# Branching over the general program after the stores have landed, with ScalarE issuing the last one

### What is the reference?

```python
x = x + 0.5 * ffn(layernorm(x))       # ffn: (silu(x Wg^T) * (x Wu^T)) Wd^T, hidden 768, int weights / 127
x = x + attention(layernorm(x))       # one head of 256, rotary q and k, softmax over 512 keys
x = x + 0.5 * ffn(layernorm(x))       # the same ffn weights
```

### Which lines change?

Two things. The compute engines wait for the stores' semaphore ahead of their branch over the general program, where before only the general program began with that wait. And the last of the four stores is issued by ScalarE, as its last step, where before SyncE issued all four.

```diff
@@ steps of "scalar"
-    hidden_hi 27, tanh 29, hidden_hi 28, hidden_hi 29
+    hidden_hi 27, tanh 29, hidden_hi 28, hidden_hi 29, last_store
@@ both_runs (ScalarE, VectorE, GpSimd, TensorE)
             eng.wait_ge(out_taken, OUTS[("flag",)] + 1)
             wide = eng.value_load(wide_flag[0:1, 0:1], min_val=0, max_val=1)
+            eng.wait_ge(stored, 16 * len(STORES))
             eng.br_lt(wide, 1, on_true=f"{name}_done", on_false=f"{name}_general").branch_hint(at_start)
             with nc.body(f"{name}_general"):
-
-                eng.wait_ge(stored, 16 * len(STORES))
                 program(1)
             nc.switch_bb(f"{name}_done")
@@ SyncE
-                for b, (start, stop) in STORES:
+                for b, (start, stop) in STORES[:-1]:
@@ ScalarE
+                def last_store():
+                    b, (start, stop) = STORES[-1]
+                    wait(out_taken, OUTS["down", BATCHES + b, stop - 1] + 1, len(OUTS))
+                    finished = out[b].rearrange("(p t) d -> p t d", t=TILES)
+                    act.dma_start(finished[:, start:stop], resid[:, b, start:stop]).then_inc(stored, 16)
```

More of the change, by code:

```diff
@@ L539, in weight_check @@
                     nc.scalar.activation(scratch, weights, ACT.Square, accum_out=squares[:, n:n + 1]).then_inc(squared, 1)
-                does = {"gate_up_weight_hi": gate_up_weight_hi, "down_weight_hi": down_weight_hi,
+                def last_store():
[3 more added lines that the diff above has]
+                    act.dma_start(finished[:, start:stop], resid[:, b, start:stop]).then_inc(stored, 16)
+                does = {"last_store": last_store, "gate_up_weight_hi": gate_up_weight_hi, "down_weight_hi": down_weight_hi,
                         "qkv_weight_hi": qkv_weight_hi, "weight_check": weight_check, "normalise": normalise, "norm_hi": norm_hi, "tanh": tanh, "hidden_hi": hidden_hi,
```

### What does the profiler show before the change?

One profiled execution on the slowest core, in us unless ns is written; L12 is line 12 of the kernel. 1 busy time (PEld: TensorE's weight loads), 2 busy tenths in 40 slices (PEclk: granted clock), 3 DMA queues, 4 the chain that ended last, 5 costly groups with the idle time before them and its releaser, 6 DMA issues.

```text
span 134.7 us, 2303 instructions; the slowest of 8 cores (132.8 to 134.7 us)
## 1 busy us (share of the span) xinstructions
PE 125.0 (93%) x794; PEld 110.7 (82%) x794; DVE 99.6 (74%) x249; ACT 70.3 (52%) x139; POOL 67.2 (50%) x77
## 2 busy tenths in 40 slices
PE   5998998899999999999997989999999999999950
PEld 5996866799888899779787878888899999999940
DVE  0859999576887967988896886868979188797520
ACT  3066899975798034154541184637366234876300
POOL 2402295859799759805426339313358002578400
PEclk9999999999999999999999999999999999999998
DMA  3899940000000000000000000000000002100031
GB/s 127 196 263 392 308 155 7 0 0 0 0 2 0 5 0 0 0 5 0 0 0 0 2 0 5 0 0 0 0 0 0 5 0 107 49 5 2 0 121 45
DMA packets 3181, 6.07 MB, mean 45 GB/s; under 512 B 608, under 2 KB 992, under 8 KB 3168
## 3 DMA queue, kind: packets, MB, share of 16 engines
q1 hardware_dynamic: 3168, 5.90, 13.9%
HBM read 4.85 MB, written 1.05 MB: 44 GB/s over the span
## 4 chain that ended last, share of the span: by engine, by line

## 5 line engine op out<-in xcount | busy, mean ns | idle before, releaser
L409 POOL TENSOR_TENSOR hid_lo<-hid,hid_hi 128x512 fp32r<-128x512 f32 (+1 forms) x30 | 31.8, 1076 | 20.3 <-ACT hid_hi L491 20.3
L397 POOL TENSOR_TENSOR rstd<-var_eps,minus_half 128x2 f32<-128x2 f32 x12 | 9.4, 785 | 30.4 <-DVE var_eps L581 30.4
L611 DVE SCALAR_TENSOR_TENSOR gated<-gated,gate_ps 128x512 f32<-128x512 f32 (+1 forms) x30 | 17.3, 578 | 5.4 <-ACT gated L482 5.0
L482 ACT ACTIVATE gated<-gate_ps 128x512 f32<-128x512 f32 (+1 forms) x30 | 15.3, 508 | 11.6 <-PE gate_ps L707 11.3
L620 DVE TENSOR_TENSOR hid<-gated,up_ps 128x512 f32<-128x512 f32 (+1 forms) x30 | 17.4, 579 | 0.8
L707 PE MATMUL gate_ps<-xt_hi,gate_up_hi 128*128 128x512 f32 (+1 forms) x62 | 16.9, 355 | 0.0
L491 ACT ACTIVATE hid_hi<-hid 128x512 fp32r<-128x512 f32 (+1 forms) x30 | 15.9, 541 | 1.4 <-DVE hid L620 1.1
L707 PE MATMUL gate_ps<-xt_lo,gate_up_hi 128*128 128x512 f32 (+1 forms) x62 | 16.4, 345 | 0.0
L707 PE MATMUL up_ps<-xt_hi,gate_up_hi 128*128 128x512 f32 (+1 forms) x62 | 16.3, 344 | 0.0
L707 PE MATMUL up_ps<-xt_lo,gate_up_hi 128*128 128x512 f32 (+1 forms) x62 | 16.3, 344 | 0.0
L707 PEld LDWEIGHTS gate_ps<-xt_lo,gate_up_hi 128*128 128x128 f32 x62 | 10.6, 188 | 1.8 <-DVE xt_lo L604 0.2
(11 more groups left out here) (130 smaller groups left out, 330.1 us busy)
## 6 DMA issues: line engine op xcount, KB each, us to landing
gate_up_int<-gate_up SPq DMA_DIRECT2D x6, 256.0 KB, 7.5
resid<-x SPq DMA_DIRECT2D x4, 256.0 KB, 5.0
turned_qk<-down SPq DMA_DIRECT2D x1, 768.0 KB, 9.4
cross<-qkv SPq DMA_DIRECT2D x2, 256.0 KB, 9.3
rope_sb<-rope SPq DMA_DIRECT2D x1, 512.0 KB, 9.1
out<-resid SPq DMA_DIRECT2D x1, 512.0 KB, 2.8
prob<-qkv SPq DMA_DIRECT2D x1, 256.0 KB, 9.9
out<-resid SPq DMA_DIRECT2D x1, 256.0 KB, 2.7
```

The lines of the kernel that those rows point to most:

```text
L397: nc.gpsimd.tensor_tensor(rstd[:, half], var_eps[:, half], minus_half[:], ALU.pow).then_inc(rstd_ready, 1)
L409: nc.gpsimd.tensor_tensor(hid_tile(hid_lo, m), hid[:, m % 3, tokens], hid_tile(hid_hi, m).bitcast(F32), ALU.subtract).then_inc(hid_lo_read ...
L482: nc.scalar.activation(gated[:, m % 2, tokens], gate_ps[m % 2][:, tokens], ACT.Tanh, scale=0.5 * WEIGHT_SCALE).then_inc(tanh_ready, 1)
L611: nc.vector.scalar_tensor_tensor(gated[:, m % 2, tokens], gated[:, m % 2, tokens], 1.0, gate_ps[m % 2][:, tokens], ALU.add, ALU.mult).then ...
```

### How fast was the old version?

| what, on core 7 unless it says otherwise | us |
|---|---|
| profiled execution | 136.51 |
| span of the profile, slowest core (the eight: 132.8 to 134.7) | 134.7 |
| PE busy | 125.0 |
| VectorE's last addition ends | 130.36 |
| last store issued by SyncE, its engine free before it | 130.4 |
| SyncE waits for the stores' landing | 2.0 |
| SyncE's branch begins | 134.3 |
| SyncE's drain, after which all engines meet at a barrier | 134.5 |
| branches of ScalarE, GpSimd, TensorE, VectorE begin | 127.2, 127.7, 128.7, 130.7 |

### What was predicted before the run?

The change was taken to act only on the tail: last issue 131.1 + landing 2.1 + end 0.7 = 133.9, plus 0.4, less 0.3, gives 134.0 us, 0.7 less than now; from median 136.67 that made 135.9 us, range 134.8 to 136.9.

### Faster or slower?

The edit saved 0.63% of the run time.

The change makes the kernel a little faster: 135.61 us against 136.50 us, medians of 20 runs each, ratio 0.9937 (95% interval 0.9920 to 0.9954). One of the 20 runs after took 147.3 us, with cores of one die at a lower granted clock (down to 0.83), and the ratio leaves it out. The profiled execution took 135.49 us, with spans of 132.6 to 133.7 us on the eight cores, where before they reached from 132.8 to 134.7.

What follows compares the result with a forecast made beforehand.

Steps and rivals of the forecast that it cites:

- both packets: Instruction-queue packets at 129 to 131 and 131 to 132.5 us, taking 1.3 and 1.5 us of one DMA engine.
- the long issue of the last store: SyncE's issue of the fourth store on core 7, at 130.4 us, taking 1.08 us against 0.56 on core 0.
- 0.3 us from a shorter issue: At the last store, given to ScalarE: no queueing behind the third store shortens the issue, 0.3 us less in the sum.
- The price: At the kernel's end: the compute engines' branches now stand on the path after the landing, 0.4 us more.
- The way to slower: At the kernel's end: the late branch waits 1.5 us for a fetch, stores landing as before, 138.2 us; slower by over 2%: 0.03.
- The sum: Tail of the slowest core: 131.1 + 2.1 + 0.7 = 133.9 us, plus 0.4, less 0.3, gives 134.0.
- the core that computes longest: Core 5, taken as the slowest once landings are 2.1 us everywhere; its last issue begins at 131.1 us.
- 0.7 us for wait, branch and barrier: After the last landing on the slowest core: 0.7 us to the end, before the 0.4 for late branches.

### Why was the prediction right, and where a step of it failed?

The prediction said 135.9 us, 0.8 less than before; the change took the kernel from 136.50 to 135.61 us, ratio 0.9937 (0.9920 to 0.9954), 0.9 us less.

- **The main cause, now shown.** Before, early branches of TensorE and VectorE set off instruction fetches that delayed the last store, on the slowest core to a landing of 3.9 us where it takes about 2.1 undisturbed. The change took these fetches out of the way, and that is its gain. With TensorE's branch alone moved behind the landing, and all else as before, the last two stores landed within 2.2 us on every core and the kernel took 135.60 us, ratio 0.9920 (0.9889 to 0.9951): all of the gain. The Trainium skill, page Runtime: NRT & Kernel Launch, section Instruction fetch mechanics, says that a sequencer fetches its own instructions in blocks of 16 KiB over a DMA queue of its own, and that a taken branch breaks the sequential prefetch. The trace agrees for TensorE: 1.2 us after its branch comes one packet of 16 KB on its instruction queue, and it goes from that place when the branch is moved. VectorE's packet is of 8 KB, half of such a block.

- **The step that failed: which fetch.** The prediction named "probably" instruction fetching and saw both packets, but tied only the one at 132 us to a branch, VectorE's, and put the long issue of the last store down to queueing behind the third. VectorE's fetch alone does no harm: with TensorE's branch late and VectorE's early it still took 1.4 us of a DMA engine at 131.9 us, and the store landed in 2.1. Queueing behind the third store makes the issue 0.43 us and not 0.33; the rest was TensorE's fetch. It takes two steps. TensorE's fetch, 1.3 us of a DMA engine from 129.9 us on, goes with a fourth issue on SyncE of 0.56 to 1.08 us, where it is 0.43 without it, and that issue ends 0.3 to 0.4 us after the fetch on all eight cores. Only a store so delayed still has packets to move when VectorE's fetch comes: on the slowest core its last nine packets of 144 start at 133.4 us, when that fetch ends. With VectorE's branch alone moved, the first step stayed (issue 0.54 to 1.05 us) and the second went (landings at most 2.7 us), and half of the gain was there: ratio 0.9969 (0.9950 to 0.9989).

- **The store's move to ScalarE was undersized.** The prediction gave it 0.3 us from a shorter issue. Alone, with the compute engines' branches not held back, it made 135.26 us, ratio 0.9894 (0.9873 to 0.9916), or 1.4 us: its issue takes 0.38 us and does not wait behind the third, so that on the slowest core its last packet starts at 132.1 us, before VectorE's fetch at 132.3. In the full change it has little left to cure: with the waits alone the kernel took 135.51 us, ratio 0.9925 (0.9899 to 0.9951), which cannot be told from the full change. The Trainium skill, page DMA: Bandwidth & Descriptors, section Issuing engines are not separate DMA queues, says that starting DMAs from several engines saves only the time that the sequencer takes to start them, which is usually small beside the transfer. Here that time was 0.2 to 0.7 us, and through VectorE's fetch behind it, it was worth more than itself, up to 1.8 us of landing.

- **The price was nearly of the right size.** The prediction put 0.4 us for branches that now stand behind the landing. In the traces the stretch from the last landing to the end of the span went from 0.4 to 0.9 us, 0.5 us more, and SyncE waits 0.7 us at the last barrier where it waited 0.2. The store's move has the ratio 0.9937 with the waits and 0.9894 without, which differ by 0.43% of 136.6, 0.6 us; side by side on one chip the waits alone took 135.51 us and the store's move alone 135.26. So the moved waits, the half that takes the fetches away, cost in the full change more than they still bring.

- **The way to slower did not come.** It was that a late branch itself waits for a fetch of 1.5 us. That would have shown between the landing and the end. The branches took 0.06 to 0.39 us, and the whole stretch from SyncE's branch at 132.8 us to the end of the span 0.9. The new fetches start at 133.9 us or later on core 4, after the end.

- **The sum came out close, with two slips against each other.** The sum added start of the last issue, landing and end for the core that computes longest. That core was indeed the slowest: 130.8 + 2.0 + 0.9 = 133.7 us on core 4, for the 134.0 forecast from a core whose last issue began 0.3 us later. But its 0.3 us for a shorter issue was counted twice, since the landing runs from the start of the issue; and its 0.7 us for wait, branch and barrier was 0.4 in the kernel before (134.3 to 134.7 us), so that with the price it said 1.1 us where the trace has 0.9. That 0.3 us too little and 0.3 too much cancel is luck. And 0.7 us less than 136.67 is 136.0, not the 135.9 it gave.

What stays open is how one fetch on one DMA engine lengthens SyncE's issue. That it does follows from the runs with and without TensorE's early branch, and from the issue's end, which on 16 of 16 cores (the kernel before, and with VectorE's branch alone moved) comes 0.3 to 0.4 us after the end of the fetch. Why an issue of ScalarE does not wait for it (0.38 us on every core, with TensorE's fetch under way as it was issued) no run shows. The landings were read from one trace of each kernel.

### What carries over to other kernels?

When the last transfer of a kernel lands late on some cores and not on others, look for packets of the instruction queues among its own, and go back 1.0 to 1.9 us to the branch that set them off. Where such a fetch is under way, two short transfers in a row at the end are better issued by two engines; without one, it made no difference that could be told (135.51 us from one engine, 135.61 from two, ratios 0.9925 and 0.9937). Of two cures for one delay take the one that puts nothing on the path: here the ratio was 0.9894 with the store's move alone and 0.9937 with the moved waits besides.

### What did the runs show of the hardware?

- A branch of TensorE, VectorE or ScalarE over the general program, which is skipped, is followed 1.0 to 1.9 us later by a packet of an instruction queue that takes 0.3 to 1.7 us. TensorE's has a queue of its own (q8 in the traces, 16 KB), VectorE and ScalarE share one (q14, 8 KB), and GpSimd's branch is followed by none. The packet belongs to the branch: q8's leaves its place when TensorE's branch alone is moved, q14's when VectorE's is.
- Such a packet holds up a store on one DMA engine: on four of eight cores the last nine of a store's 144 packets started within 0.01 us of its end.
- A second store issued right behind the first by the same engine costs 0.43 us instead of 0.33 to 0.35, and 0.54 to 1.08 us while TensorE's packet is under way; it then ends 0.3 to 0.4 us after that packet.
- Between the start of a branch and the drain behind it lie 0.2 us for SyncE and GpSimd, 0.45 for TensorE, 0.5 for ScalarE and 0.6 for VectorE, early or late alike. TensorE's drain itself takes 0.7 to 0.8 us in the early place and 0.03 to 0.06 in the late one.
